# Masked depthwise convolution and GDN: input and output in the kernel's own layout, pooled pieces summed on TensorE, end of the last unit reordered

**Trace summary.** How to read it: one execution, slowest core, us unless ns; L and a number is a source line. 1 busy time by engine, 2 the same in 40 slices (tenths; PEclk the granted TensorE clock), 3 DMA queues, 4 the chain that set the end, 5 groups by cost and what they waited for, 6 DMA issues and landing times.

```text
span 237.3 us, 2889 instructions
## 1 busy us (share of the span) xinstructions
PE 162.6 (69%) x938; PEld 60.6 (26%) x938; DVE 193.9 (82%) x227; ACT 163.2 (69%) x179; POOL 151.9 (64%) x81
## 2 busy tenths in 40 slices
PE   0006140039796999786978999788979979796980
PEld 0002130013232423231324332323333323231320
DVE  5764029995999699996997799989999999999881
ACT  2320356774998199959991599699929494859790
POOL 2000003333597949996989299998977969689940
PEclk9999999999999799999995999999999999999996
DMA  7999992999599989999999879996647484838887
GB/s 185 257 257 252 252 257 44 266 259 255 124 249 328 267 280 234 236 387 310 310 332 285 280 178 264 366 335 233 190 144 210 136 248 127 272 97 271 256 254 237
DMA packets 18021, 57.70 MB, mean 243 GB/s; under 512 B 3859, under 2 KB 3862, under 8 KB 18006
## 3 DMA queue, kind: packets, MB, share of 16 engines
q1 hardware_dynamic: 15552, 50.93, 74.7%
q10 hardware_dynamic: 2454, 6.59, 9.8%
HBM read 26.05 MB, written 25.17 MB: 216 GB/s over the span
## 4 chain that ended last, share of the span: by engine, by line
DVE 36%; DMA 18%; PE 14%; ACT 9%; POOL 8%; SPq 6%; issue 6%; ACTq 1%; DVEq 0%; POOLq 0%
DVE acc L507 19%; DMA ximg<-in_x 17%; DVE y L507 11%; PE acc L464 8%; POOL work L551 6%; ACT pool_out L336 4%; SPq L264 3%; PE den L481 3%; SPq L266 3%; DVE work L536 2%; ACT acc L371 2%; DVE part_x L530 2%; ACT work L379 2%; POOL work L545 2%; PE acc L462 1%
## 5 line engine op out<-in xcount | busy, mean ns | idle before, releaser
L507 DVE SCALAR_TENSOR_TENSOR acc<-ximg,taps,acc 128x1016 f32<-128x1016 f32 x82 | 104.8, 1278 | 19.8 <-PE acc L464 9.5
L551 POOL TENSOR_TENSOR work<-y,work 128x1024 f32<-128x1024 f32 x45 | 106.3, 2377 | 17.1 <-ACT work L410 17.1
L481 PE MATMUL den<-work,gam_e 96*32 96x512 f32 x540 | 81.0, 595 | 6.1 <-DMA sqd<-work 2.1
L545 POOL TENSOR_TENSOR work<-y 128x1024 f32<-128x1024 f32 x24 | 45.5, 1896 | 57.9 <-DVE y L526 57.9
L482 PE MATMUL den<-sqd,gam_e 96*32 96x512 f32 x180 | 80.7, 595 | 0.0
L507 DVE SCALAR_TENSOR_TENSOR y<-ximg,taps,acc 128x1016 f32<-128x1016 f32 x48 | 61.1, 1273 | 1.7
L336 ACT ACTIVATE pool_out<-ximg 128x1920 bf16<-128x1920 f32 (+2 forms) x22 | 41.0, 1866 | 25.5 <-DMA ximg<-in_x 24.7
L464 PE MATMUL acc<-ximg,diag 128*128 128x512 f32 (+1 forms) x112 | 58.3, 647 | 0.0
L410 ACT ACTIVATE work<-den,beta_e 128x1024 f32<-128x1024 f32 x45 | 49.6, 1103 | 4.6 <-PE den L482 4.5
L371 ACT ACTIVATE acc<-ximg,par_s,taps 128x1024 f32<-128x1024 f32 x34 | 40.7, 1198 | 2.4 <-DVE y L526 2.3
L379 ACT ACTIVATE work<-y 128x1024 f32<-128x1024 f32 x21 | 22.0, 1049 | 24.2 <-DVE y L526 24.2
(11 more groups left out here) (56 smaller groups left out, 58.6 us busy)
## 6 DMA issues: line engine op xcount, KB each, us to landing
out_y<-work SPq DMA_DIRECT2D x47, 384.0 KB, 3.3
ximg<-in_x SPq DMA_DIRECT2D x32, 384.0 KB, 6.4
sqd<-work ACTq DMA_DIRECT2D x45, 128.0 KB, 3.4
out_y<-work SPq DMA_DIRECT2D x45, 128.0 KB, 4.1
ximg<-in_x SPq DMA_DIRECT2D x12, 432.0 KB, 7.8
ximg<-in_x SPq DMA_DIRECT2D x36, 128.0 KB, 6.7
ximg<-in_x SPq DMA_DIRECT2D x12, 144.0 KB, 9.0
ximg<-in_x SPq DMA_DIRECT2D x4, 336.0 KB, 4.4
```

The source lines that it names most:

```text
L481: nc.tensor.matmul(den[own, n % 2, j:j + BANK], gam_e[:, own], held(n)[0:C, j:j + BANK], start=True, stop=True)
L507: return nc.vector.scalar_tensor_tensor(out=tap_to(dst, tap), in0=tap_in(n, tap), scalar=tap_w(b, s, tap), in1=tap_to(src, tap), op0=ALU.m ...
L545: nc.gpsimd.tensor_tensor(held(n), result(n), result(n), ALU.mult).then_inc(squared_pool, 1)
L551: nc.gpsimd.tensor_tensor(held(n), result(n), held(n), ALU.mult).then_inc(scaled, 1)
```

**Timings so far.**

- time, median of 2: 240.37 us
- time of the profiled execution: 239.08 us
- its span: 237.3 us
- DVE busy: 193.9 us (82%)
- ACT busy: 163.2 us (69%)
- PE busy: 162.6 us (69%)
- POOL busy: 151.9 us (64%)
- DMA moved: 57.70 MB, mean 243 GB/s
- packets: 18021, of which 3859 under 512 B
- chain that ended last: DVE 36%, DMA 18%, PE 14%, ACT 9%, POOL 8%, SPq 6%, issue 6%

**Task.**

```
# x: (4, 96, 128, 128) float32
pooled = x.mean(axis=(2, 3))                       # (4, 96)
t = relu(gamma * (pooled @ w1.T - mean) * rsqrt(var + 1e-5) + beta)      # (4, 24)
wt = (t @ w2.T + b2).reshape(4 * 96, 1, 3, 3) * mask   # 4 taps live: three of the row above, and left
y = depthwise_conv3x3(x, wt, padding=1) + bias     # weights of each image and channel
out = y * rsqrt(conv1x1(y * y, gamma_eff) + beta_eff)
```

**Patch.**

`kernel()` now lays x out on the host: for each image and slot the rows of all 128 partitions, chunk by chunk, with the zero row above the image included. A load is one unbroken stretch of memory to 128 partitions, and a store one of 128 partitions; the output is put together on the host. The zeroing of the pad row on GpSimd and the wait for it go. Of the second image three pieces, not two, are requested without waiting for a convolution. DVE's addition of the two halves (`add_halves`) goes, and TensorE sums the six columns of `part` itself. At the end, moves of squares and of the fourth quarter change place or queue, and six matmuls that keep TensorE running (`keep_awake`) stand ahead of the last denominators.

```diff
-    LOADS = 4 * 16
+    LOADS = 2 * 16
@@ load_rows
-            own = max(top, 1) if s == 0 else top
-            a = s * QR - 1
-            sp.dma_start(img(b)[0:C, s, own * W:end * W], flat[b, :, (a + own) * W:(a + end) * W]).then_inc(x_loaded[i], 16)
-            a = SLOTS * QR - 1
-            sp.dma_start(img(b)[C:P, s, top * W:end * W],
-                         flat[b, s * CD:(s + 1) * CD, (a + top) * W:(a + end) * W]).then_inc(x_loaded[i], 16)
+            rows = x[b, s, P * W * top:P * W * end].rearrange("(p f) -> p f", p=P)
+            sp.dma_start(img(b)[:, s, top * W:end * W], rows).then_inc(x_loaded[i], 16)
@@ load_second
-            if i >= 2:
-                sp.wait_ge(convolved, 2 * (i - 2) + 2)
+            if i >= SLOTS:
+                sp.wait_ge(convolved, 2 * (i - SLOTS) + 2)
@@ store
-            r = s * QR + u * UR
-            sp.dma_start(out[b, :, r:r + UR, :].rearrange("c r w -> c (r w)"), held(n)[0:C]).then_inc(stored[n % WORKS], 16)
-            r = SLOTS * QR + u * UR
-            sp.dma_start(out[b, s * CD:(s + 1) * CD, r:r + UR, :].rearrange("c r w -> c (r w)"),
-                         held(n)[C:P]).then_inc(stored[n % WORKS], 16)
+            sp.dma_start(out[n], held(n)).then_inc(stored[n % WORKS], 16)
@@ hidden_sums
-            pe.wait_ge(halves_added, b)
+            pe.wait_ge(pooled_act, pools_done(b))
             pe.wait_ge(normed, n - 1)
-            for s in range(SLOTS):
-                ins = hidden_sum(n, s, part_x[:, s:s + 1], s == 0, s == SLOTS - 1)
+            for i, (_, s) in enumerate(PIECES):
+                ins = hidden_sum(n, s, part[:, i:i + 1], i == 0, i == LAST_PIECE)
             ins.then_inc(hid_summed, 1)
@@
-        def add_halves(dve, b):
-            dve.wait_ge(pooled_act, pools_done(b))
-            nc.vector.tensor_tensor(part_x[:, :], part[:, 0:SLOTS], part[:, SLOTS:2 * SLOTS], ALU.add).then_inc(halves_added, 1)
@@ sync
-            sp.wait_ge(pads_zeroed, 1)
...
-            for t in range(UNITS_ALL + 1):
+            for t in range(UNITS_ALL - 1):
...
+            store(sp, LAST - 5)
+            move_fourth(sp, LAST)
+            store(sp, LAST - 4)
+            move_fourth(sp, LAST + 1)
+            move_fourth(sp, LAST + 2)
+            for n in range(LAST - 3, LAST):
+                store(sp, n)
@@ scalar
                 move_d(act, at(t, 1))
+                if t == UNITS_ALL - 2:
+                    move_d(act, LAST - 1)
                 base_on_act(act, at(t + 1, 1))
-            move_d(act, LAST - 1)
             rsqrt(act, LAST - SLOTS - 1)
             base_on_act(act, LAST + 2)
             square_last(act, 0)
             rsqrt(act, LAST - 3)
-            move_fourth(act, LAST)
             square_last(act, 1)
             rsqrt(act, LAST - 2)
-            move_fourth(act, LAST + 1)
             rsqrt(act, LAST - 1)
-            rsqrt_last(act, 0)
-            move_fourth(act, LAST + 2)
             square_last(act, 2)
             square_last(act, 3)
+            rsqrt_last(act, 0)
             rsqrt_last(act, 1)
@@ tensor
-            for t in range(UNITS_ALL + 1):
+            for t in range(UNITS_ALL):
...
+            pe.wait_ge(normed, LAST - SLOTS - 1)
+            keep_awake(LAST - SLOTS)
+            for n in range(LAST - SLOTS, LAST):
+                denominators(pe, n)
@@ gpsimd
-            nc.gpsimd.memset(ximg[0:C, :, 0, 0:W], 0.0).then_inc(pads_zeroed, 1)
```

More of the change, by code:

```diff
@@ L42, with conv_gdn @@
 FETCH_FROM = 2
-def conv_gdn(nc, x, par, biasrow, out, widths):
-    B, C, H, W = x.shape
+def conv_gdn(nc, x, par, biasrow, out, shape, widths):
+    B, C, H, W = shape
     QR = H // QUARTERS
@@ L75, in conv_gdn @@
     LAST_PARTS = ((LAST, 0, N), (LAST + 1, 0, N), (LAST + 2, 0, HALF), (LAST + 2, HALF, N), (FOURTH, 0, HALF), (FOURTH, HALF, N))
-    flat = x.rearrange("b c h w -> b c (h w)")
     assert P == 128 and N % BANK == 0
@@ L93, in conv_gdn @@
         part = sb("part", [P, len(PIECES) + 1])
-        part_x = sb("part_x", [P, SLOTS])
         taps = sb("taps", [P, 2 * SLOTS * TAPS])
@@ L127, in conv_gdn @@
         x_loaded = [sem(f"x_loaded{i}") for i in range(len(PIECES))]
-        pads_zeroed = sem("pads_zeroed")
         warm_set = sem("warm_set")
@@ L142, in conv_gdn @@
         pooled_dve = sem("pooled_dve")
-        halves_added = sem("halves_added")
         hid_summed = sem("hid_summed")
@@ L295, in store, with move_fourth @@
                 return
-            b, u, s = place(n)
             sp.wait_ge(scaled, n + 1)
-            r = s * QR + u * UR
-            sp.dma_start(out[b, :, r:r + UR, :].rearrange("c r w -> c (r w)"), held(n)[0:C]).then_inc(stored[n % WORKS], 16)
-            r = SLOTS * QR + u * UR
-            sp.dma_start(out[b, s * CD:(s + 1) * CD, r:r + UR, :].rearrange("c r w -> c (r w)"),
-                         held(n)[C:P]).then_inc(stored[n % WORKS], 16)
+            sp.dma_start(out[n], held(n)).then_inc(stored[n % WORKS], 16)
+        def move_fourth(sp, n):
+            s = n - LAST
+            sp.wait_ge(convolved, 2 * n + 2)
+            sp.wait_ge(summed, LAST - SLOTS)
+            sp.dma_start(fourth[s * CD:(s + 1) * CD], result(n)[C:P]).then_inc(fourth_moved, 16)
         def store_last(sp, k):
             n, lo, hi = LAST_PARTS[k]
-            r = (n - LAST) * QR + (UNITS - 1) * UR
             sp.wait_ge(scaled_dve, k + 1)
-            sp.dma_start(out[B - 1, :, r + lo // W:r + hi // W, :].rearrange("c r w -> c (r w)"),
-                         held(n)[0:C, lo:hi]).then_inc(stored[n % WORKS], 16)
+            sp.dma_start(out[n, 0:C, lo:hi], held(n)[0:C, lo:hi]).then_inc(stored[n % WORKS], 16)
         def stores(n):
-            return 2 if n < LAST else sum(n == m for m, _, _ in LAST_PARTS)
+            return 1 if n < LAST else sum(n == m for m, _, _ in LAST_PARTS)
         def wait_stored(engine, n):
             if n >= WORKS:
-                engine.wait_ge(stored[n % WORKS], 32 * (n // WORKS))
+                engine.wait_ge(stored[n % WORKS], 16 * (n // WORKS))
         def wait_squared(engine, n):
@@ L388, in move_d @@
             act.dma_start(sqd[s * CD:(s + 1) * CD, t % 2], held(n)[C:P]).then_inc(d_moved[t % 2], 16)
[L390 to L394, removed]
         def square_last(act, k):
@@ L421, in hidden_sum, with keep_awake @@
             return nc.tensor.matmul(hid_in(n), w1r[:, s].rearrange("p t g -> p (t g)"), col, start=first, stop=last)
+        def keep_awake(n):
+            for _ in range(WAKING):
+                nc.tensor.matmul(den[:, n % 2, 0:BANK], bias_p[:, 0], ones[:, :], start=True, stop=True)
         def first_hidden_sums(pe):
@@ L430, in first_hidden_sums @@
                 if k == 2:
-                    for _ in range(WAKING):
-                        nc.tensor.matmul(den[:, 0, 0:BANK], bias_p[:, 0], ones[:, :], start=True, stop=True)
+                    keep_awake(0)
             ins.then_inc(hid_summed, 1)
         def hidden_sums(pe, b, n):
-            pe.wait_ge(halves_added, b)
+            pe.wait_ge(pooled_act, pools_done(b))
             pe.wait_ge(normed, n - 1)
-            for s in range(SLOTS):
-                ins = hidden_sum(n, s, part_x[:, s:s + 1], s == 0, s == SLOTS - 1)
+            for i, (_, s) in enumerate(PIECES):
+                ins = hidden_sum(n, s, part[:, i:i + 1], i == 0, i == LAST_PIECE)
             ins.then_inc(hid_summed, 1)
@@ L704, in _ @@
             for n in range(BLOCKS):
-                b, u, s = place(n)
-                if (u, s) == (TAPS_UNIT, 0) and b < B - 1:
-                    add_halves(dve, b + 1)
                 conv(dve, n)
@@ L760 @@
     }
+    rows = np.pad(np.asarray(x), ((0, 0), (0, 0), (1, 0), (0, 0)))
+    B, _, H, W = x.shape
+    QR, UR = H // QUARTERS, 8
+    slots = [np.concatenate([rows[:, :, s * QR:s * QR + QR + 1], rows[:, s * CD:(s + 1) * CD, SLOTS * QR:]], 1)
+             for s in range(SLOTS)]
+    chunks = [np.stack([a[:, :, r:r + UR + (r + UR == QR)].reshape(B, -1) for a in slots], 1) for r in range(0, QR, UR)]
     arrays = {
-        "x": np.ascontiguousarray(x),
+        "x": np.ascontiguousarray(np.concatenate(chunks, 2)),
         "par": np.ascontiguousarray(np.concatenate(list(fields.values()), 1)),
@@ L768 @@
     aps = {n: nc.dram_tensor(f"in_{n}", a.shape, F32, kind="ExternalInput").ap() for n, a in arrays.items()}
-    out = nc.dram_tensor("out_y", arrays["x"].shape, F32, kind="ExternalOutput").ap()
-    conv_gdn(nc, out=out, widths=[(name, a.shape[1]) for name, a in fields.items()], **aps)
+    units = QR // UR
+    blocks = B * units * SLOTS
+    out = nc.dram_tensor("out_y", (blocks + 1, 128, UR * W), F32, kind="ExternalOutput").ap()
+    conv_gdn(nc, out=out, shape=x.shape, widths=[(name, a.shape[1]) for name, a in fields.items()], **aps)
     r = run_bass_kernel_spmd(nc, [{f"in_{n}": a for n, a in arrays.items()}], core_ids=[0])
-    return r.results[0]["out_y"]
+    made = r.results[0]["out_y"]
+    held = made[:blocks].reshape(B, units, SLOTS, 128, UR, W)
```

(6 more changed lines are left out.)

**Predicted.** The prediction took DVE to bound the kernel from about 35 us on, and transfers of the first image before that. Terms 0.4 + 5 + 1.5 + 1 = 7.9 us took 240.4 to 232.5 us, range 225.5 to 236.5.

**Outcome.** The kernel after takes 217.15 us (median of 11 runs, 216.45 to 220.18), beside 240.23 us for the kernel before in the same comparison (median of 10 runs, 236.52 to 242.50), 23.1 us less. The forecast was 232.5 us, range 225.5 to 236.5.

The account below looks back on a forecast made before the run.

Parts of the forecast that it names:

- I expect that rate to stay: First-image loads, 18 to 24 us: DMA engines full at 257 GB/s, rate unchanged with same bytes and packet size.
- The 17.66 us: Wait ended by one load of the first image, cited for that image being limited by transfers.
- The alternative that the forecast gave: If unbroken reads run well above 257 GB/s, first image lands some 5 us sooner, time near 226; no chance given.
- the addition of the halves on DVE: Three additions on DVE's chain, 1735 ns each, 5.2 us in all, replaced by TensorE matmuls: 5 us saved.
- The changes of image: DVE idle before L507, 19.8 us, partly pooling waiting for loads; fewer issues and an early piece save 1.5 us.
- The end: Earlier last move of squares saves at most 1.46 us of DVE's wait, later rsqrt gives some back: 1 us.
- The start of the loads: Before the first image, the wait for the zeroed pad (0.32 us) goes, with some queueing: about 0.4 us.

**Why the prediction was wrong on the size.**

The forecast was faster, 232.5 us, by 7.9 us; measured were 217.15 us, 23.1 us less than before by the medians over all runs and 20.7 us by the ratio.

**The main cause is the range of partitions of each load.** Before, each load was one DMA to 96 partitions and one to 32; now it is one DMA to all 128. With only that cut put back, on the new memory layout, the kernel took 228.63 us, 11.5 us more, and the loads fell from above 410 to 251 GB/s. The rivals fell: with the rows 64 KiB apart in memory, as channels were before, but one DMA of 128 partitions, the kernel took 217.36 us and loaded at 419 GB/s; with each load in two DMAs of 128 partitions it took 218.91 us at 391 GB/s.

The step that failed first: "I expect that rate to stay", argued from the same bytes in packets of the same size, with the engines full at 257 GB/s. Full engines were read as a limit of the chip. They were only busy with slower packets: the share is 1.02 to 1.05 at 251, 391 and 420 GB/s alike. The 17.66 us that were read as one wait are the time from the last issue to the last landing of the first image; the longest single wait of ScalarE for a load was 6.8 us. The first image landed 9.5 us sooner where 0.4 us stood in the sum. The alternative that the forecast gave, 226 us if "the unbroken reads" run faster, had the rate right in direction and the reason wrong, as unbroken reads make no difference here; its gain for the first image, some 5 us, was half of the 9.5 us measured.

The Trainium skill, page "SBUF — State Buffer", section on the DMA port swizzle, gives each of 16 ports eight partitions: 0 to 63 lie on eight ports, 64 to 127 on the other eight. The same page of the Trainium skill, section "Can I just issue two DMAs to hit both halves?", says that two DMAs, one to each half, serialize. By that table a DMA of 96 puts eight rows on each port of one half and four on the other, and the DMA of 32 four more on the other; an estimate from the page is 8 / 12 of the full rate if the two run one behind the other, 275 GB/s of 413. Measured were 251 to 255 GB/s, near it, but no run here looks at a port, so this is the likely reason and not a shown one. The Trainium skill's page "DMA: Bandwidth & Descriptors", section "Latency and other measured facts", tells of copies in HBM that slow down at row distances of 2 MiB and more; at 64 KiB this case's loads show none of it (419 GB/s).

**The second cause is the addition of the halves on DVE, and here the size was off by half.** That it stands on the path, and costs 5 us, was right for DVE itself: 1.65 us each time. But with only the addition put back the kernel took 227.25 us, 10.1 us more (228.10 us with the slowest of its four runs counted). The forecast saw the three additions and not what followed: DVE's next block is late, TensorE, which needs it, stands for 2.37 us, its clock falls to 0.50, and the next base takes 3.60 us for what takes 1.87 us, which DVE then waits for. With the addition still on DVE, but ten matmuls that nobody reads in that gap, the kernel took 222.15 us, so 5.1 us of the addition's cost was the clock. The trace of before showed it: behind the second addition,

```profile
126.00:128.00 2.00, 2.00 (x3) 0.68 (x2) 1.93 (x3) 0.00 (x0) 2.00 (x2) 0.50 0.98 256
```

The page of before showed 5 tenths in that slice of the clock and 7 in the slice behind the first addition, and the forecast did not ask why. The fall is not certain at each addition, though. In the kernel before TensorE stood equally long behind the second and the third:

```profile
125.18 0.59 PE L462 MATMUL acc<-ones,bias_p 96*128 96x512 bf16 x1 [2.25 <-DVE y L526]
125.56 3.61 PE L464 MATMUL acc<-ximg,diag 128*128 128x512 f32 x4
...
173.80 0.38 PE L462 MATMUL acc<-ones,bias_p 96*128 96x512 bf16 x1 [2.25 <-DVE y L526]
174.01 1.87 PE L464 MATMUL acc<-ximg,diag 128*128 128x512 f32 x4
```

The clock fell behind the second and stayed at 1.00 behind the third. In the profiled run of before the clock thus cost 1.5 us behind the first addition, 2.9 us behind the second and nothing behind the third, 4.4 us; with the addition put back into the kernel after, it fell behind all three. What decides between the two is open. On the Trainium skill's page "TensorE: Matmul & The Clock Gate", Part 1 has the clock fall after idleness and rise with activity; the traces agree in the direction (0.50 behind 2.37 us of standing, 1.00 with the gap filled).

**The changes of image** were put at 1.5 us. DVE's idle time before the taps fell by 6.4 us (19.8 to 13.4), most of it the late base. About 2.0 us, in the middle of image 2 and not at a change of image, is loads: ScalarE stood 3.04 us there for a load in the kernel before and not at all after, and the kernel with the cut put back loses 1.6 us there again.

**The end** was put at 1 us and gave 0.2 us: TensorE's wait for the moved squares went, but with the first reciprocal root placed later DVE starts its scaling 3.57 us behind its last tap and not 2.81 us. DVE's four scalings then take 4.16 us, 5.17 before; GpSimd was still at work for their first 0.73 us, and for 1.74 us before. The start of the loads, 0.4 us, is too small to be told apart.

The two causes add up to the whole within the spread of the runs: 11.5 + 10.1 = 21.6 us, beside 20.7 us by the ratio and 23.1 us by all medians. The two traces say the same of their 21.1 us: 9.5 us from the first image, 5.0 us from the additions, 4.4 us from the clock behind them, 2.5 us from loads in images 2 and 3, 0.2 us from the end, less 0.5 us lost in small steps. What the stores in one DMA, the third piece requested early and the end give was not tried one by one; together it is too small to be told from the spread.

**What to carry to other kernels.**

A full DMA share says that the engines are busy, not that they are fast: compare GB/s between DMAs of different partition ranges before you call a transfer bound by bandwidth, and lay data out so that one DMA reaches all 128 partitions, even if its rows lie apart in memory.

A small instruction on the engine that sets the pace costs more than its length when another engine waits through it: look at the granted clock of TensorE in the stretch behind it, and count the matmuls that run at half clock.

**What the runs showed of the hardware.**

**A cut into 96 and 32 partitions costs 40% of the load rate** (251 against 420 GB/s), at full engines, while a cut of each row into two packets of about 2 KB costs 7% (391).

**An addition of three numbers per partition took 1.73 us, and ended with GpSimd's instruction.** In the kernel before, GpSimd and DVE around the second addition, and a DVE instruction of the same kind and size from the setup, while GpSimd stands:

```profile
118.73 4.72 POOL L551 TENSOR_TENSOR work<-y,work 128x1024 f32<-128x1024 f32 x2
```

```profile
119.41 1.73 DVE L530 TENSOR_TENSOR part_x<-part 128x3 f32<-128x3 f32 x1
```

```profile
5.08 0.16 DVE L673 TENSOR_TENSOR beta_e<-par_s 128x3 f32<-128x3 f32 x1
```

GpSimd's first of two ends at 118.73 + 2.36 = 121.09 us, the addition at 121.14. With the addition put back into the kernel after, the third one ended at 155.58 us, and GpSimd's instruction at 153.18 + 2.36 = 155.54 us. The Trainium skill, page "SBUF — State Buffer", says in its part on the shared port pair that a DVE instruction with two inputs in SBUF and a GpSimd instruction that reads SBUF exclude each other, and that the later one waits for the whole of the first; the traces agree to 0.05 us. No run took GpSimd's work away from there. The taps, which read one input from PSUM, keep 1.27 to 1.28 us throughout.

**TensorE's clock can halve at a short gap.** It was granted 0.50 behind sums of one column and 2.37 us of standing, and 1.00 with 0.19 us of standing in place of that. It is not certain: of three such gaps in the kernel before (2.25 to 2.35 us) two were followed by half clock and one by full clock. Ten matmuls with no reader behind each addition made a whole kernel 5.1 us faster.
